# Three of four query projections moved from the prologue into the first rounds of an attention kernel

## What was changed

The prologue makes the first pair's queries alone, from a weight slice of their own (wq_raw0). The other three pairs' queries are a new step U in rounds 2 and 3 of the first pair: TensorE into outT and tp, ScalarE into outT_sb, GpSimd splits them. The other key weights are loaded and split apart as well, the value weights are split after U2, and the five value projections of the first two pairs all stand in the second pair. The core of the diff:

```diff
-     'S P0 E0 V1 E1 Z K H L X B1',
+     'S E0 V1 E1 Z K H L X B1',
...
+FIRST = (
+    ('S E0 E1 X M1 R0',
+     'S E0 E1 Z K H L X B1',
+     'S U1 E0 E1 U2 X M0 Q',
+     'S U3 E0 E1 X B0'),
+    ('S V0 E0 V1 E1 X M1',
+     'S E0 E1 Z K H L X B1',
+     'S V2 E0 V3 E1 X M0',
+     'S E0 V4 E1 X B0'),
+)
+
+
 def chunk_schedule(first, last):
 
     out = []
     for p in range(PAIRS):
         for t in range(QT):
-            for word in ROUNDS[p][t].split():
+            for word in (FIRST if first and p < len(FIRST) else ROUNDS)[p][t].split():
...
+                elif kind == "U":
+                    step = (kind, 0, i)
...
-            return slot[:, 1, p] if p < 2 else tail[:, p - 2]
+            return tp if p == 2 else outT
...
-            sp.dma_start(wk_raw[:], wk).then_inc(wk_in, 16)
+            sp.dma_start(wk_raw0[:], wk[:, :, :P]).then_inc(wk_in[0], 16)
             for b in range(2):
                 cols = slice(b * HALF, b * HALF + HALF)
                 sp.dma_start((x_raw, x_late)[b][:], x[0, :, :, cols]).then_inc(x0_in[b], 16)
+            sp.dma_start(wq_raw0[:], wq[:, :, :P]).then_inc(wq_in[0], 16)
             for i in range(2):
                 part = slice(i * MC // 2, (i + 1) * MC // 2)
                 sp.dma_start(mt_raw[:, part], mt[:, part]).then_inc(mt_in[i], 16)
-                sp.dma_start(wq_raw[:, part], wq[:, part]).then_inc(wq_in[i], 16)
             sp.dma_start(bk_sb[:], bk).then_inc(bk_in, 16)
             sp.dma_start(mask_raw[:], mask[0]).then_inc(mask_in, 16)
+            sp.dma_start(wq_raw[:], wq[:, :, P:]).then_inc(wq_in[1], 16)
+            sp.dma_start(wk_raw[:], wk[:, :, P:]).then_inc(wk_in[1], 16)
             sp.dma_start(wv_raw[:], wv).then_inc(wv_in, 16)
...
                         sp.wait_ge(wv_lo, 1)
+                        if isinstance(n, int) and n == 0:
+                            sp.wait_ge(wk_lo, 2)
+                        if isinstance(n, int) and n < 2:
+                            sp.wait_ge(q_filled, PAIRS if n else 1)
...
-            pool.wait_ge(wv_hi, 1)
-            nc.gpsimd.tensor_tensor(wv2[1][:], wv_raw[:], wv2[0][:], ALU.subtract).then_inc(wv_lo, 1)
+            pool.wait_ge(wk_hi, 2)
+            nc.gpsimd.tensor_tensor(wk2[1][:, :, P:], wk_raw[:], wk2[0][:, :, P:], ALU.subtract).then_inc(wk_lo, 1)
             for t in range(2, QT):
                 lower_tile(t)
...
+                    if kind == "U":
+                        pool.wait_ge(q_copied, i)
+                        nc.gpsimd.tensor_copy(q2[0][:, i], outT_sb[:]).then_inc(qhi_done, 1)
+                        pool.wait_ge(qhi_done, i + 1)
+                        nc.gpsimd.tensor_tensor(q2[1][:, i], outT_sb[:], q2[0][:, i], ALU.subtract).then_inc(qlo_done, 1)
+                        if i == 2:
+                            pool.wait_ge(wv_hi, 1)
+                            nc.gpsimd.tensor_tensor(wv2[1][:], wv_raw[:], wv2[0][:], ALU.subtract).then_inc(wv_lo, 1)
...
-            act.wait_ge(wk_in, 16)
-            nc.scalar.copy(wk2[0][:], wk_raw[:]).then_inc(wk_hi, 1)
+            act.wait_ge(wk_in[0], 16)
+            nc.scalar.copy(wk2[0][:, :, :P], wk_raw0[:]).then_inc(wk_hi, 1)
             for b in range(2):
                 cols = slice(b * HALF, b * HALF + HALF)
                 act.wait_ge(x0_in[b], 16)
                 nc.scalar.copy(x2[0][:, :, cols], (x_raw, x_late)[b][:]).then_inc(xhi_ready, 1)
+            act.wait_ge(wq_in[0], 16)
+            nc.scalar.copy(wq0[0][:], wq_raw0[:]).then_inc(wq_hi, 1)
             for i in range(2):
                 part = slice(i * MC // 2, (i + 1) * MC // 2)
                 act.wait_ge(mt_in[i], 16)
                 nc.scalar.copy(mt2[0][:, part], mt_raw[:, part]).then_inc(mt_hi, 1)
-                act.wait_ge(wq_in[i], 16)
-                nc.scalar.copy(wq2[0][:, part], wq_raw[:, part]).then_inc(wq_hi, 1)
             act.wait_ge(bk_in, 16)
             act.wait_ge(filled[0], 1)
             keys_hi(0, 0)
-            for p in range(PAIRS):
-                act.wait_ge(q_filled, p + 1)
-                nc.scalar.activation(q2[0][:, p], q_bank(p), ACT.Identity, scale=-SCALE).then_inc(qhi_done, 1)
-                if p == 1:
-                    act.wait_ge(wv_in, 16)
-                    nc.scalar.copy(wv2[0][:], wv_raw[:]).then_inc(wv_hi, 1)
+            act.wait_ge(wq_in[1], 16)
+            nc.scalar.copy(wq2[0][:], wq_raw[:]).then_inc(wq_hi, 1)
+            act.wait_ge(q_filled, 1)
+            nc.scalar.activation(q2[0][:, 0], first_q, ACT.Identity, scale=-SCALE).then_inc(qhi_done, 1)
+            act.wait_ge(wk_in[1], 16)
+            nc.scalar.copy(wk2[0][:, :, P:], wk_raw[:]).then_inc(wk_hi, 1)
...
+                    if kind == "U":
+                        act.wait_ge(q_filled, i + 1)
+                        if i >= 2:
+                            act.wait_ge(qlo_done, i)
+                        nc.scalar.activation(outT_sb[:], q_bank(i), ACT.Identity, scale=-SCALE).then_inc(q_copied, 1)
+                        if i == 2:
+                            act.wait_ge(wv_in, 16)
+                            nc.scalar.copy(wv2[0][:], wv_raw[:]).then_inc(wv_hi, 1)
...
             dve.wait_ge(k0_hi, 1)
             keys_lo(0, 0)
-            for p in range(PAIRS):
-                dve.wait_ge(qhi_done, p + 1)
-                nc.vector.scalar_tensor_tensor(out=q2[1][:, p], in0=q_bank(p), scalar=-SCALE, in1=q2[0][:, p],
-                                               op0=ALU.mult, op1=ALU.subtract).then_inc(qlo_done, 1)
+            dve.wait_ge(qhi_done, 1)
+            nc.vector.scalar_tensor_tensor(out=q2[1][:, 0], in0=first_q, scalar=-SCALE, in1=q2[0][:, 0],
+                                           op0=ALU.mult, op1=ALU.subtract).then_inc(qlo_done, 1)
+            dve.wait_ge(wq_hi, 2)
+            nc.vector.tensor_tensor(wq2[1][:], wq_raw[:], wq2[0][:], ALU.subtract).then_inc(wq_lo, 1)
...
+            pe.wait_ge(wq_hi, 1)
+            pe.wait_ge(wq_lo, 1)
             for i in range(2):
                 pe.wait_ge(mt_hi, i + 1)
-                pe.wait_ge(wq_hi, i + 1)
                 pe.wait_ge(mt_lo, i + 1)
-                pe.wait_ge(wq_lo, i + 1)
-            for p in range(PAIRS):
-                products(q_bank(p), lambda a, k: wq2[a][:, k, P * p:P * p + P],
-                         lambda b, k: mt2[b][:, k], split(MC)).then_inc(q_filled, 1)
-
-            pe.wait_ge(wv_hi, 1)
-            pe.wait_ge(wv_lo, 1)
-            pe.wait_ge(ident_ready, 1)
+                terms = [(a, b, n) for a, b in TERMS for n in range(i * MC // 2, (i + 1) * MC // 2)]
+                for n, (a, b, m) in enumerate(terms):
+                    last = nc.tensor.matmul(first_q, wq0[a][:, m], mt2[b][:, m], start=(i == 0 and n == 0),
+                                            stop=(i == 1 and n == len(terms) - 1))
+            last.then_inc(q_filled, 1)
...
-                            pe.wait_ge(qlo_done, max(2, p + 1))
+                            pe.wait_ge(qlo_done, p + 1)
...
+                    if kind == "U":
+                        if i == 1:
+                            pe.wait_ge(wq_hi, 2)
+                            pe.wait_ge(wq_lo, 2)
+                        if i == 3:
+                            pe.wait_ge(q_copied, 1)
+                        products(q_bank(i), lambda a, k: wq2[a][:, k, P * (i - 1):P * i], lambda m, k: mt2[m][:, k],
+                                 split(MC)).then_inc(q_filled, 1)
...
+                        if isinstance(n, int) and n == 1:
+                            pe.wait_ge(wk_hi, 2)
+                            pe.wait_ge(wk_lo, 2)
```

More of the change, by code:

```diff
@@ L87, in chunk_schedule @@
                     step = (kind, 0, i)
-                elif kind in "NP":
-                    if kind == "P" and not first or kind == "N" and last:
+                elif kind == "N":
+                    if last:
                         continue
-                    step = ("V", 1 if kind == "N" else 0, i)
+                    step = ("V", 1, i)
+                elif kind == "U":
+                    step = (kind, 0, i)
                 elif kind in "WC":
@@ L172, in build @@
         mt_raw = sb("mt_raw", [P, MC, E], F32, pre)
-        wq_raw = sb("wq_raw", [P, MC, INNER], F32, pre)
+        wq_raw0 = sb("wq_raw0", [P, MC, P], F32, pre)
+        wq_raw = sb("wq_raw", [P, MC, INNER - P], F32, pre)
+        wk_raw0 = sb("wk_raw0", [P, DC, P], F32, pre)
+        wk_raw = sb("wk_raw", [P, DC, INNER - P], F32, pre)
+        wv_raw = sb("wv_raw", [P, DC, INNER], F32, pre)
+        wq0 = [sb("wq0_hi", [P, MC, P], F32R, pre), sb("wq0_lo", [P, MC, P], F32R, pre)]
         mt2 = [sb("mt_hi", [P, MC, E], F32R, pre), sb("mt_lo", [P, MC, E], F32R, pre)]
-        wq2 = [sb("wq_hi", [P, MC, INNER], F32R, pre), sb("wq_lo", [P, MC, INNER], F32R, pre)]
-        wk_raw = sb("wk_raw", [P, DC, INNER], F32, pre)
-        wv_raw = sb("wv_raw", [P, DC, INNER], F32, pre)
```

(37 more changed lines are left out.)

## The program it belongs to

```python
q = (M @ Wq.T).reshape(e, h, dh).transpose(1, 0, 2)      # e 512, h 8, dh 64
k, v = jnp.split(x @ Wkv.T + bkv, 2, axis=-1)             # x 6250 x 256
sim = jnp.einsum('hid,hjd->hij', q, k) * dh ** (-0.5)
sim = jnp.where(mask, sim, -1000000000.0)
attn = jax.nn.softmax(sim, axis=-1)
out = jnp.einsum('hij,hjd->hid', attn, v)
out = out.transpose(1, 0, 2).reshape(e, h * dh) @ Wo.T + bo
m = layer_norm(out + M)
ffn = jax.nn.relu(m @ W1.T + b1) @ W2.T + b2
z = layer_norm(ffn + m)
```

## Baseline

| | before |
|---|---|
| median time | 700.93 us |
| profiled execution | 701.8 us, span 700.0 us |
| TensorE busy | 633.1 us (90%) |
| VectorE busy | 552.6 us (79%) |
| ScalarE busy | 364.3 us (52%) |
| GpSimd busy | 246.0 us (35%) |
| chain that ended last | PE 57%, DVE 18%, issue 8%, SPq 7%, DMA 4% |

### Its profile

The page is one execution under the profiler, slowest core; times in us unless marked ns, Lnnn a source line. Parts: engine busy times, 40 slices in busy tenths (PEclk is TensorE's granted clock), DMA queues, the critical chain, the costliest instruction groups (busy, mean ns, idle before and its releaser), DMA issues.

```text
span 700.0 us, 11125 instructions
## 1 busy us (share of the span) xinstructions
PE 633.1 (90%) x3382; PEld 397.7 (57%) x3382; DVE 552.6 (79%) x688; ACT 364.3 (52%) x658; POOL 246.0 (35%) x305
## 2 busy tenths in 40 slices
PE   3967999999999999998999999999999697999994
PEld 2655555554565555555655556655555344688883
DVE  5378899989999999997998999899999835333334
ACT  5355655565656555664555565556556413333332
POOL 2212453236322642264223632263222404422223
PEclk9998999999999999999999999999999899799998
DMA  8037798988888889888888888888887982133211
GB/s 285 1 78 203 202 220 207 250 210 200 215 242 200 216 212 231 224 200 201 204 227 202 209 220 246 199 197 216 204 202 179 253 234 93 31 97 104 99 60 60
DMA packets 54938, 128.37 MB, mean 183 GB/s; under 512 B 15840, under 2 KB 19424, under 8 KB 54624
## 3 DMA queue, kind: packets, MB, share of 16 engines
q1 hardware_dynamic: 44128, 101.97, 56.3%
q10 hardware_dynamic: 10752, 25.70, 14.3%
HBM read 23.80 MB, written 1.05 MB: 35 GB/s over the span
## 4 chain that ended last, share of the span: by engine, by line
PE 57%; DVE 18%; issue 8%; SPq 7%; DMA 4%; ACT 3%; ACTq 2%; DVEq 1%; POOL 1%; POOLq 0%
PE tail L855 14%; PE slot L827 12%; DVE st L681 8%; PE tail L752 8%; PE slot L752 7%; PE slot L906 6%; SPq L350 6%; PE slot L914 6%; DVE prob L671 5%; DMA pt<-st 2%; PE tail L862 2%; ACT prob L533 2%; ACTq L569 2%; DMA wq_raw<-in_wq 1%; PE slot L786 1%
## 5 line engine op out<-in xcount | busy, mean ns | idle before, releaser
L533 ACT ACTIVATE prob<-prob,negmax 128x896 f32<-128x896 f32 x224 | 233.8, 1044 | 213.0 <-DVE negmax L671 195.9
L671 DVE CUSTOM_DVE_ANT_0 prob<-slot,lower,negmax_old 128x896 f32<-128x896 f32 x224 | 249.0, 1149 | 42.1 <-PE slot L827 30.0
L681 DVE STREAM_TRANSPOSE st<-prob 128x1792 f32<-128x1792 f32 x112 | 228.6, 2041 | 3.5 <-DMA pt<-st 3.2
L855 PE MATMUL tail<-pt,val 128*64 128x512 f32 x784 | 185.2, 607 | 7.1 <-ACT outT_sb L553 5.7
L827 PE MATMUL slot<-k_hi,q_hi 64*128 64x448 f32 x448 | 95.3, 416 | 18.7 <-DVE negmax L671 15.3
L855 PEld LDWEIGHTS tail<-pt,val 128*64 128x64 f32 x784 | 51.5, 138 | 103.0 <-issue 94.6
L827 PEld LDWEIGHTS slot<-k_hi,q_hi 64*128 64x128 f32 x448 | 43.9, 184 | 86.3 <-issue 76.9
L827 PE MATMUL slot<-k_hi,q_lo 64*128 64x448 f32 x448 | 84.3, 364 | 0.0
L827 PE MATMUL slot<-k_lo,q_hi 64*128 64x448 f32 x448 | 84.1, 363 | 0.0
L430 POOL TENSOR_TENSOR total<-total,alpha 128x8 f32<-128x8 f32 x28 | 5.8, 207 | 196.8 <-ACT alpha L573 196.8
L443 POOL TENSOR_TENSOR k_lo<-k_raw,k_hi 128x896 fp32r<-128x896 f32 x27 | 57.1, 2115 | 3.9 <-POOL k_hi L440 0.2
(11 more groups left out here) (112 smaller groups left out, 814.2 us busy)
## 6 DMA issues: line engine op xcount, KB each, us to landing
pt<-st SPq DMA_DIRECT2D x672, 112.0 KB, 3.0
pt<-st ACTq DMA_DIRECT2D x224, 112.0 KB, 3.3
w_raw<-in_w SPq DMA_DIRECT2D x32, 256.0 KB, 2.8
x_raw<-in_x SPq DMA_DIRECT2D x13, 448.0 KB, 4.0
mask_raw<-in_mask SPq DMA_DIRECT2D x7, 448.0 KB, 4.7
mt_raw<-in_mt SPq DMA_DIRECT2D x2, 512.0 KB, 8.2
wq_raw<-in_wq SPq DMA_DIRECT2D x2, 512.0 KB, 8.7
wo_raw<-in_wo SPq DMA_DIRECT2D x1, 1024.0 KB, 6.6
```

Of the source, the lines that this page charges most:

```text
L533: nc.scalar.activation(unit, unit, ACT.Exp, bias=negmax[:, p, u:u + 1], scale=-1.0, accum_out=psumrow[:, p, u:u + 1]).then_inc(exp_done, 1)
L671: nc.vector.tensor_tensor_reduce(out=prob[:, i % 2, h].rearrange("p (b n) -> p b n", b=2), in0=slot[:, j, :, :HALF], in1=lower[:, i].rearr ...
L681: nc.vector.transpose(st[:, g].rearrange("p b k (t i) -> p k b t i", t=2)[:, :, :, t2], prob[:, i % 2].rearrange("p h (k b i) -> p (h k) b ...
L855: last = nc.tensor.matmul(outT[DH * h:DH * h + DH], val[:, val_at(i, parity ^ (p < 0)), head(p, h)], moving, start=(i == 0), stop=(i == KT ...
```

## Measured

The edit saved 1.2% of the run time.

| | before | after |
|---|---|---|
| median time | 700.93 us (701.53 with the run beside it) | 694.81 us (692.36 to 695.23, four runs) |
| ratio | | 0.9881, 95% interval 0.9857 to 0.9904 |
| profiled execution | 701.8 us, span 700.0 | 695.23 us, span 693.1 |
| TensorE busy | 633.1 us | 635.1 us (92%) |
| VectorE busy | 552.6 us | 549.6 us (79%) |

The kernel is faster, by the ratio 0.0119 x 700.93 = 8.3 us; the medians in the table, of three or four runs each, lie 6.1 and 6.7 us apart. The ratio isn't their quotient; I go by it because it comes with an interval. A second set of runs of the same code gave 693.1 us and 0.9877 (0.9852 to 0.9902), 8.6 us. The three last rows of the table show where: 10.08 us are gained at the first scores, 8.32 are left at the third pair, and 8.21 at the last pair, so the five chunks between pass the gain on.

The account below looks back on a forecast made before the run. The prediction took the query products ahead of the first scores as the bound: scores read 11.2 us earlier, the third pair 11 us earlier after gains and losses in the rounds, then equal schedules; 690.0 us, 687.5 to 693.5 in 8 of 10.

Parts of the forecast that it names:

- The start: First chunk's prologue: scores issue near 17.5 us, VectorE reads them near 19.3, 11.2 us ahead of the 30.49 of before.
- A pair's queries: Prologue on TensorE: a quarter of the 12.56 us of query products, 3.1 us, stays ahead of the first scores.
- The rounds: First two pairs, first chunk: after the first read near 19.3 us, round 0 of the third pair comes near 58.5.
- The deal of the values: First pair's rounds: keys stand alone, so the 3.57 us VectorE idle, from value products and keys sharing a round, goes.
- Two query products in one round: First pair, round 2 takes two query products, round 3 one: about 2 us of VectorE idle ahead of round 3.
- The late moves: First moves wait for the low part of the values, ending near 36 us; the wait for landing costs 2 to 3.
- The strongest rival: Rounds turn serial because ScalarE takes each query ahead of its exponentials; gain lost, about 703 us; any slowdown had chance 0.04.

## Looking back

### Why the prediction was right in direction and too large in size

The main cause of the outcome: the 36 query products of three pairs no longer stand between the loads and the first scores. In the kernel before they put 8.16 us between the first and the last pair's queries, and VectorE now reads its first scores at 20.41 us instead of 30.49. Of these 10.08 us, 8.32 are left at the third pair of heads and 8.21 at the last pair of the last chunk; the ratio, 0.9881, makes it 8.3 us.

Point by point, in the order of the prediction:

- **The start.** It was forecast at 19.3 us, by a load of the other query weights that ends near 14 us and a cast that stands ahead of the first pair's. The chain was right, the load was mis-sized: the cast began at 15.92 us, and the read came at 20.41, 1.1 us late. In a second run of the same kernel it began at 14.87 and the read came at 19.59. With the mask's load behind those weights the cast began at 13.29 and the read came at 18.34; with the first pair's cast ahead of the others', at 18.98. A pair's queries were priced at 3.1 us, a quarter of the 12.56 us before; the three other pairs took 2.72 each there, the first more, since TensorE began them at a granted clock of 0.50 (16.3 to 18.2 us).
- **The rounds.** The prediction put 58.5 - 19.3 = 39.2 us between the first read and the third pair, nearly the 38.95 of before. It was 40.71, and 40.40 in the second run. This is the step that went wrong, and the term it lacked is TensorE's clock: with the queries gone TensorE waits 1.9 us for the first scores' queries and 1.4 us for the second scores' bank, and the granted clock then falls to 0.50, 1.2 of 2.4 GHz. The second scores took 2.61 us where the third took 1.41, the second pair's keys 3.82 instead of 2.43 as before the change. With products that nobody reads in these two waits the distance was 38.59 us, 2.1 us less. The Trainium skill (TensorE: Matmul & The Clock Gate, What's actually happening) describes a gate that halves the array's clock by how busy it has been recently. The traces without and with these products agree with it (0.50 and 1.00 from the second scores on); why the clock fell here and stayed at full with the mask loaded later, after waits as long as in a kernel in which it fell, stays open. The 38.95 us of before weren't free of it either: at 51.06 us, in the second pair, twelve score products took 2.61 us, and VectorE then stood idle for 2.53.
- **The deal of the values** (none of the five value products left in the first pair, all in the second) gains, as forecast: the 3.57 us of idle in the first pair are gone. Put alone on the kernel before, it took the distance from 38.95 to 35.35 us, 3.6 us, and the time to 0.9951 of before. The query work then costs 5.4 us of its 10.1 back, the 2.1 us of low clock among them, which the prediction had not priced apart.
- **Two query products in one round** were priced at about 2 us of idle; it was 2.88. With one product a round it was nothing, at 1.6 us more idle in another round (2.40 us against 0.77, both at full clock), 0.8 us better in all.
- **The late moves.** The low part of the values was to end near 36 us and cost 2 to 3 us through landings. It ended at 40.2 and held the moves to 40.22, but the wait for a landing was 0.49 us. With the split ahead of the first chunk the moves started at 32.97, and the distance was about 1 us shorter than in like runs. So the mechanism was right, its price two to three times too high.
- **The strongest rival**, rounds made serial by ScalarE's query copies, at 703 us, didn't come: the longest idle of VectorE is 2.88 us.

Summed up: 10.9 us were forecast, 8.3 and 8.6 measured. About 1.1 us are missing at the start and 1.5 in the rounds, where 2.1 us of low clock came in and the landings cost less than priced. The median of 694.81 us lies 1.3 us above the range that was given, up to 693.5; by the ratio the time is 0.9881 x 700.93 = 692.6 us, inside it, as the second run's median of 693.1 is. In part that is luck: landings priced 1 to 2 us too high made up for some of the 2.1 us of clock.

### What to carry to other kernels

Work that one engine does for later stages only should not stand ahead of the first stage; but price what it costs where it goes, by the longest free stretch of that engine in each round. Here one pair's query products, 2.7 us, fitted beside the scores of rounds 2 and 3, two pairs' in one round did not. New gaps on an engine can also cost it its clock, as in both profiled executions here: look at the granted clock in them, and in the kernel that you compare with. A prologue's casts should follow the order in which their results are needed; these reorderings, the spread queries and a second bank for the values brought the time to 0.9777 of before (686.54 us), where the change alone had 0.988. With products that nobody reads in the prologue as well it was 0.9728 (683.31 us), a step that the intervals don't separate and the traces don't explain.

### What the runs showed of the hardware that was not expected

- The second scores and the second pair's keys ran at half the clock in both profiled executions of the change. With the first pair's query cast put first TensorE waited 1.41 and 1.40 us ahead of the first and second scores, and the clock fell again; with the mask loaded later it waited 1.41 and 1.40 us too, 0.6 us earlier in the span, and the clock stayed at full. The kernel before had its slow stretch elsewhere, from 50 to 57 us, and with the new deal of the values alone it came at 41 to 47 us. What decides it was not settled.
- Twenty-four products of 128 columns, 5.38 us on TensorE just ahead of the keys, didn't raise the clock: 448 columns still took 0.37 us each, against 0.20 us later. The column of granted clock reads 1.00 in that early stretch all the same, so there the durations are to be trusted.
- Landings of the same load moved by 1.6 us from execution to execution (a cast that waits for the same load began at 14.43, 14.87, 15.35, 15.92 and 16.03 us), more than most single changes to the prologue were worth.
